# Moving VectorE work of two state-space layers to ScalarE, GpSimd and TensorE, and halving the score slots of a softmax attention

**Profile.** One profiled execution on the slowest core, in us unless ns is written; L12 is line 12 of the kernel. 1 busy time (PEld: TensorE's weight loads), 2 busy tenths in 40 slices (PEclk: granted clock), 3 DMA queues, 4 the chain that ended last, 5 costly groups with the idle time before them and its releaser, 6 DMA issues. The chain is left out here.

```text
span 3743.0 us, 37707 instructions
## 1 busy us (share of the span) xinstructions
PE 2739.5 (73%) x10772; PEld 1434.4 (38%) x10772; DVE 2808.4 (75%) x3415; ACT 2088.2 (56%) x3166; POOL 1719.0 (46%) x1213
## 2 busy tenths in 40 slices
PE   5875677787787787368777788747686776866775
PEld 4554344444444444122222322214343444434443
DVE  2443599999999999656566665428999999989996
ACT  1333576777777777124444444427675765756763
POOL 0000267867767769500000000005767767677686
PEclk8998788898898899668888888867797887978888
DMA  2011101101101101064233333020011101011011
GB/s 82 23 34 60 39 24 46 51 29 46 51 29 46 51 29 43 31 107 69 50 59 63 63 45 63 18 71 23 34 40 45 63 23 62 31 47 60 27 53 51
DMA packets 102175, 176.56 MB, mean 47 GB/s; under 512 B 10517, under 2 KB 89149, under 8 KB 92894
## 3 DMA queue, kind: packets, MB, share of 16 engines
q1 hardware_dynamic: 97759, 161.69, 16.3%
q0 software_dynamic: 4224, 12.59, 1.0%
HBM read 139.70 MB, written 34.14 MB: 46 GB/s over the span
## 5 line engine op out<-in xcount | busy, mean ns | idle before, releaser
L998 POOL TENSOR_TENSOR l_h<-l_h,l_c_all 128x512 f32<-128x512 f32 x1024 | 1482.0, 1463 | 713.8 <-DVE l_h L929 692.4
L929 DVE TENSOR_TENSOR_SCAN l_h<-l_dA,l_ps_dbu 128x512 f32<-128x512 f32 x1024 | 1209.5, 1204 | 137.0 <-PE l_ps_dbu L1122 80.8
L1122 PE MATMUL l_ps_dbu<-ident,l_dub 128*128 128x128 f32 x4096 | 692.5, 303 | 280.0 <-DVE l_h L929 255.1
L800 ACT ACTIVATE l_dub<-l_duT,l_b_tok 128x512 f32<-128x512 f32 x1024 | 723.7, 712 | 283.0 <-PE l_ps_dbu L1122 282.9
L1122 PEld LDWEIGHTS l_ps_dbu<-ident,l_dub 128*128 128x128 f32 x4096 | 521.4, 154 | 779.0 <-DVE l_h L929 532.3
L814 ACT ACTIVATE l_dA<-l_dt,l_a_neg 128x512 f32<-128x512 f32 x1024 | 724.2, 711 | 0.2
L1109 PE MATMUL l_ps_y<-l_h,ident 128*128 128x512 f32 x1024 | 630.4, 703 | 105.3 <-DVE l_h L897 104.9
L1385 DVE TENSOR_REDUCE l_q_max<-l_ring 128x2 f32<-128x1024 f32 x256 | 312.6, 1224 | 291.4 <-PE l_ring L1662 290.7
L1547 ACT ACTIVATE l_probs<-l_ring 128x1024 f32<-128x1024 f32 x256 | 261.3, 1023 | 401.8 <-PE l_ring L1671 400.7
L897 DVE TENSOR_TENSOR l_h<-l_h 128x512 f32<-128x512 f32 x512 | 459.4, 900 | 26.3 <-POOL l_h L998 25.9
L958 POOL DMA_INDIRECT l_x_in<-x_dram,l_idx_x x32 | 33.2, 1037 | 899.1 <-DMA l_idx<-in_idx 886.0
(11 more groups left out here) (195 smaller groups left out, 2835.1 us busy)
## 6 DMA issues: line engine op xcount, KB each, us to landing
l_c_all<-c_rows_dram SPq DMA_DIRECT2D x64, 1024.0 KB, 4.8
l_res<-x_dram SPq DMA_DIRECT2D x24, 512.0 KB, 5.6
parts_dram<-l_parts SPq DMA_DIRECT2D x48, 256.0 KB, 2.7
l_qs<-parts_dram SPq DMA_DIRECT2D x48, 256.0 KB
l_ks<-parts_dram SPq DMA_DIRECT2D x48, 256.0 KB
l_x_in<-x_dram SPq DMA_DIRECT2D x16, 512.0 KB, 5.4
x_dram<-l_res SPq DMA_DIRECT2D x16, 512.0 KB, 2.9
su_cond_w<-in_cond_w SPq DMA_DIRECT2D x1, 5120.0 KB, 14.9
```

The source lines that it names most:

```text
L800: return act.activation(dub[:, n % 2, t, :], duT[:, p, t, :], ACT.Copy, scale=b_tok[:, p, t, n:n + 1])
L929: dve.tensor_tensor_scan(h[:, h_slot(s), :], dA[:, s % DA_RING, :], ps_dbu[:, dbu_slot(s), :], 0.0, ALU.mult, ALU.add).then_inc(scan_ok, 1)
L998: pool.tensor_tensor(h[:, h_slot(s), :], h[:, h_slot(s), :], c_all[:, (n // C_GROUP) % 2, n % C_GROUP, :], ALU.mult).then_inc(hc_ok, 1)
L1122: last = pe.transpose(ps_dbu[:, dbu_slot(s), t * P:(t + 1) * P], dub[:, n % 2, t, j * P:(j + 1) * P], ident[:])
```

**Timings so far.**

| what | value |
|---|---|
| time, median of 3 runs | 3747.55 us (3745.87 to 3753.39) |
| profiled execution: its own time, its span | 3744.64 us, 3743.0 us |
| busy over the span: PE, DVE, ACT, POOL | 2739.5, 2808.4, 2088.2, 1719.0 us |
| L852, DVE, layer norm's apply 128x256, x64 | 46.6 us |
| L881, DVE, softplus' maximum 128x512, x64 | 73.1 us |
| L864, DVE, scalar_tensor_tensor of the convolution, mean of one | 881 ns |
| L1385, DVE, row maximum of two heads 128x1024, x256 | 1224 ns each, idle ahead of it 291.4 us |
| L381, DVE, maximum over 128x512 from PSUM (layer L0) | 686 ns each |
| L1547, ACT, exponential of two heads 128x1024, x256 | 1023 ns each, idle ahead of it 401.8 us |
| L754, ACT, copy of 128x512 from PSUM | 586 ns each |
| a stretch of L3, 2900 to 3300 us: scans on DVE, mean of the pair add L897 | 171 scans, 1115 ns |

**Reference program.**

```python
def _mamba(xn, ...):                        # L1 and L3, DI=512, N=16 states
    xz = jnp.einsum('bsd,ed->bse', xn, in_proj_w)
    x_in, z = jnp.split(xz, 2, axis=-1)
    u = silu(causal depthwise conv of 4 taps over x_in)
    dt_r, B, C = jnp.split(jnp.einsum('bsd,ed->bse', u, x_proj_w), ...)
    dt = jax.nn.softplus(jnp.einsum('bsr,dr->bsd', dt_r, dt_proj_w) + dt_proj_b)
    A = -jnp.exp(A_log)
    def step(h, inp):
        dA = jnp.exp(dt_t[:, :, None] * A)
        h = h * dA + (dt_t * u_t)[:, :, None] * B_t[:, None, :]
        y = jnp.einsum('bdn,bn->bd', h, C_t)
        return (h, y)
    y = scan(step) + u * D_param
    return jnp.einsum('bsd,ed->bse', y * jax.nn.silu(z), out_proj_w)

def _L2_cond_ref(x, emb, src_mask, ...):    # per batch and head
    att = jax.nn.softmax(jnp.einsum('bnhl,bmhl->bnmh', q, k) + (1.0 - mask) * -1000000.0, axis=2)
    y = jnp.einsum('bnmh,bmhl->bnhl', att, v)
```

**Change tried.** In the state-space layers: layer norm's apply goes from VectorE to ScalarE (VectorE makes a small shift vector for it); softplus is computed as max(x, 0) + log(1 + exp(-|x|)), which drops VectorE's clip and adds an Abs on ScalarE; dt times u goes to GpSimd, and the gating by silu(z) from GpSimd to VectorE, where it takes the place of the skip term; the skip term u*D becomes a TensorE matmul with a diagonal matrix; and for one channel block in four (DIRECT) the pair isn't added on VectorE, but TensorE adds both states with a matmul each. The gate rows are loaded batch by batch. In the softmax attention the ring is four slots of one bank, and each matmul, maximum and exponential handles one head.

The diff, cut to its core:

```diff
+DIRECT = JB - 1
+ADDED = PAIRED - N // 2
+def adds_before(q):
+    return q // JB * (JB - 1) + min(q % JB, DIRECT)
...
+                def ln_apply(b):
+                    act.wait_ge(shift_ok, b + 1)
+                    for t in range(TB):
+                        last = act.activation(x_in[:, t, :], x_in[:, t, :], ACT.Identity, scale=rstd[:, t:t + 1], bias=shift[:, t:t + 1])
+                    last.then_inc(xn_ok, 1)
...
                 def dt_raw(b, j):
                     act.wait_ge(dt_mm, b * JB + j + 1)
-                    act.activation(dt_in[:, j, :], misc[:], ACT.Identity, bias=vec(vecs, L + "_dt_b")[:, j:j + 1]).then_inc(dti_ok, 1)
...
+                    act.activation(dt_in[:, j, :], misc[:], ACT.Identity, bias=vec(vecs, L + "_dt_b")[:, j:j + 1])
+                    act.activation(work[:, j, :], misc[:], ACT.Abs, bias=vec(vecs, L + "_dt_b")[:, j:j + 1]).then_inc(dti_ok, 1)
                 def softplus_exp(b, j):
-                    act.wait_ge(clip_ok, b * JB + j + 1)
-                    act.activation(work[:, j, :], work[:, j, :], ACT.Exp).then_inc(dt_exp, 1)
+                    act.wait_ge(dti_ok, b * JB + j + 1)
+                    act.activation(work[:, j, :], work[:, j, :], ACT.Exp, scale=-1.0).then_inc(dt_exp, 1)
                 def softplus_log(b, j):
                     act.wait_ge(dt_exp, b * JB + j + 1)
...
                 def prep_step(s, b, p):
-                    if s == 9: ln_rstd(b)
+                    if s == 8: ln_rstd(b)
+                    if s == 10: ln_apply(b)
...
-                    if s in (41, 43, 45, 47): softplus_exp(b, (s - 41) // 2)
-                    if s in (42, 44, 46, 48): softplus_log(b, (s - 42) // 2)
-                    if s in (54, 56, 58, 60): du_tok(b, p, (s - 54) // 2)
+                    if s in (40, 42, 44, 46): softplus_exp(b, (s - 40) // 2)
+                    if s in (41, 43, 45, 47): softplus_log(b, (s - 41) // 2)
...
-                def ln_apply(b):
+                def ln_shift(b):
                     dve.wait_ge(rstd_ok, b + 1)
-                    for t in range(TB):
-                        last = dve.tensor_scalar(x_in[:, t, :], x_in[:, t, :], moments[:, t, 0:1], rstd[:, t:t + 1], ALU.subtract, ALU.mult)
-                    last.then_inc(xn_ok, 1)
+                    dve.scalar_tensor_tensor(shift[:], moments[:, :, 0], -1.0, rstd[:], ALU.mult, ALU.mult).then_inc(shift_ok, 1)
...
-                def clip(b, j):
-                    dve.wait_ge(dti_ok, b * JB + j + 1)
-                    if j == 0:
-                        dve.wait_ge(u_ok, b * 2 + 1)
-                    dve.tensor_scalar(work[:, j, :], dt_in[:, j, :], 30.0, None, ALU.min).then_inc(clip_ok, 1)
-                def dt_max(b, p, j):
+                def softplus_sum(b, p, j):
                     dve.wait_ge(ln_ok, b * JB + j + 1)
-                    dve.tensor_tensor(dt[:, p, j, :], dt_in[:, j, :], work[:, j, :], ALU.max).then_inc(dt_ok, 1)
-                def dt_u(b, p, j):
-                    dve.wait_ge(dt_ok, b * JB + j + 1)
-                    dve.tensor_tensor(dt_in[:, j, :], dt[:, p, j, :], u[:, p, j, :], ALU.mult).then_inc(du_ok, 1)
-                def y_skip(b, p, j):
+                    dve.scalar_tensor_tensor(dt[:, p, j, :], dt_in[:, j, :], 0.0, work[:, j, :], ALU.max, ALU.add).then_inc(dt_ok, 1)
+                def y_gate(b, p, j):
                     dve.wait_ge(sum_ok, b * PAIRED + PAIRED - JB + j + 1 + CREDIT)
                     if j == 0:
                         dve.wait_ge(out_mm, b * OUT_PARTS + 1)
-                    dve.scalar_tensor_tensor(y[:, j, :], u[:, p, j, :], vec(vecs, L + "_D")[:, j:j + 1], ps_y[:, j, :], ALU.mult, ALU.add).then_inc(y_ok, 1)
+                        dve.wait_ge(u_ok, b * 2 + 2)
+                    dve.tensor_tensor(y[:, j, :], ps_y[:, j, :], z[:, p, j, :], ALU.mult).then_inc(y_ok, 1)
...
                 def add_states(b, s):
-                    if s // JB % 2:
+                    if s // JB % 2 and s % JB != DIRECT:
...
-                        if s // JB % 2:
-                            dve.wait_ge(add_ok, b * PAIRED + pair_of(s)[0] - JB + 1 + CREDIT)
+                        if s // JB % 2 and s % JB == DIRECT:
+                            dve.wait_ge(sum_ok, b * PAIRED + pair_of(s)[0] - JB + 1 + CREDIT)
+                        elif s // JB % 2:
+                            dve.wait_ge(add_ok, b * ADDED + adds_before(pair_of(s)[0]) - (JB - 1) + 1 + CREDIT)
                         else:
...
-                def silu_gate(b, p, j):
-                    if j == 0:
-                        pool.wait_ge(u_ok, b * 2 + 2)
-                    pool.wait_ge(y_ok, b * JB + j + 1)
-                    pool.tensor_tensor(y[:, j, :], y[:, j, :], z[:, p, j, :], ALU.mult).then_inc(yg_ok, 1)
+                def dt_u(b, p, j):
+                    pool.wait_ge(dt_ok, b * JB + j + 1)
+                    pool.tensor_tensor(dt_in[:, j, :], dt[:, p, j, :], u[:, p, j, :], ALU.mult).then_inc(du_ok, 1)
...
                         pool.wait_ge(scan_ok, b * UNITS + s + 1 + CREDIT)
                         pool.tensor_tensor(h[:, h_slot(s), :], h[:, h_slot(s), :], c_all[:, (n // C_GROUP) % 2, n % C_GROUP, :], ALU.mult).then_inc(hc_ok, 1)
+                        if has_prep and s in (43, 45, 47, 49): dt_u(b + 1, 1 - p, (s - 43) // 2)
...
+                for j in range(JB):
+                    dt_u(0, 0, j)
                 batches(pool, body)
-                for j in range(JB):
-                    silu_gate(B - 1, (B - 1) % 2, j)
...
-                    if s in (53, 55, 57, 59): du_turn(b, (s - 53) // 2, after_post)
-                def sum_states(b, s):
+                    if s in (55, 57, 59, 61): du_turn(b, (s - 55) // 2, after_post)
+                def skip_term(b, p, j):
+                    if first(b):
+                        if j == 0:
+                            pe.wait_ge(diag_ok, 1)
+                    else:
+                        pe.wait_ge(y_ok, b * JB - JB + j + 1)
+                    pe.matmul(ps_y[:, j, :], diag_d[:, j, :], u[:, p, j, :], start=True, stop=False, skip_group_check=True)
+                def sum_states(b, p, s):
                     n, j = s // JB, s % JB
                     if n % 2:
                         q, s0 = pair_of(s)
-                        if q < JB and not first(b):
-                            pe.wait_ge(y_ok, b * JB - JB + j + 1)
-                        pe.wait_ge(add_ok, b * PAIRED + q + 1 + CREDIT)
-                        pe.matmul(ps_y[:, j, :], ident[:], h[:, h_slot(s0), :], start=(q < JB), stop=(n == N - 1), skip_group_check=True).then_inc(sum_ok, 1)
+                        if q < JB:
+                            skip_term(b, p, j)
+                        if j == DIRECT:
+                            pe.wait_ge(hc_ok, b * UNITS + s + 1 + CREDIT)
+                            pe.matmul(ps_y[:, j, :], ident[:], h[:, h_slot(s0), :], start=False, stop=False, skip_group_check=True)
+                            pe.matmul(ps_y[:, j, :], ident[:], h[:, h_slot(s), :], start=False, stop=(n == N - 1), skip_group_check=True).then_inc(sum_ok, 1)
+                        else:
+                            pe.wait_ge(add_ok, b * ADDED + adds_before(q) + 1 + CREDIT)
+                            pe.matmul(ps_y[:, j, :], ident[:], h[:, h_slot(s0), :], start=False, stop=(n == N - 1), skip_group_check=True).then_inc(sum_ok, 1)
...
 GU = 2 * TB
 V_COLS = P // GH
-RING = 2
+RING = 4
...
                         pair, t = i // TB, i % TB
-                        act.wait_ge(exp_mm, b * PAIRS * TB + i + 1)
-                        if i % GU == 0 and not (first(b) and i < 2 * GU):
-                            act.wait_ge(pv_ok, b * GROUPS + i // GU - 1)
-                        act.activation(probs[:, pair % GH, :, t, :], ring[:, n % RING, :, :], ACT.Exp).then_inc(exp_ok, 1)
-                        n += 2 if i < HALF_USES or has_next else 1
+                        for half in range(2):
+                            act.wait_ge(exp_mm, b * HEAD_USES + 2 * i + half + 1)
+                            if i % GU == 0 and half == 0 and not (first(b) and i < 2 * GU):
+                                act.wait_ge(pv_ok, b * GROUPS + i // GU - 1)
+                            act.activation(probs[:, pair % GH, half, t, :], ring[:, n % RING, :], ACT.Exp).then_inc(exp_ok, 1)
...
-                def max_scores(b, p, u, slot):
+                def max_scores(b, p, u, half, slot):
                     pair, t = u // TB, u % TB
-                    if u == 0:
+                    if u == 0 and half == 0:
                         pe.wait_ge(stack_ld, (b + 1) * 16 * 13)
-                    for i in range(2):
-                        hd = 2 * pair + i
-                        last = pe.matmul(ring[:, slot, i, :], qs[0:MAX_AT, p, hd, t * P:(t + 1) * P], ks[0:MAX_AT, p, hd, :], start=True, stop=True)
-                    last.then_inc(s_mm, 1)
-                def exp_scores(b, p, u, slot):
```

(94 more changed lines are left out.)

64 lines of the change are left out of this document (32 added, 32 removed).

**Outcome.** Change in run time: -4.6%.

The kernel after takes 3576.3 us (median of 4 runs, 3575.32 to 3587.08) against 3750.5 us before on the same chip: a ratio of 0.954, 95% interval 0.951 to 0.957, about 174 us less.

What follows compares the result with a forecast made beforehand. VectorE was taken to set the pace in the state-space layers, with TensorE becoming fullest after the change. From 3748 us, 200 for those layers and 55 for the softmax attention were subtracted: about 3490 us, range 3400 to 3600.

Steps and rivals of the forecast that it cites:

- state-space term: State-space layers L1 and L3: 12 and 13 us less a batch, eight batches each, 200 us in all.
- strongest way to a slower kernel: State-space layers: ScalarE and TensorE lose their lead, denser TensorE gets lower clock; 5 us a batch, about 3830 us; slower 0.05.
- A tiny shift vector: Layer norm in the state-space layers: the only work coming back to VectorE against about 20 us a batch removed.
- softplus' last step: Softplus on VectorE, state-space layers: falls from 1.14 us to about the convolution's 0.88, saving 1.0 us a batch.
- dearer adds: Pair adds on VectorE in L3 cost more than L1's 0.77 us, leaving VectorE at 127 us a batch there.
- TensorE becomes the fullest engine: State-space layers: 12 more float32 matmuls a batch add 15 us, putting TensorE at 122 us in L1, 125 in L3.
- ScalarE stays below that: State-space layers: ScalarE, at 99 us a batch plus eight small activations, stays less full than TensorE.
- softmax term: Softmax attention, L2: one-bank slots take back about half of TensorE's 110 us idle, 50 to 60 us over the layer.

**Why the prediction held, and where a step of it failed.**

I forecast 3490 us, 260 us less, as 200 from the two state-space layers and 50 to 60 from the softmax attention. 3576 lies in the range, but the two terms missed in opposite ways: 71 and 87 us between first and last scan or exponential. That the total still fell inside is in part luck: the range ended at 3600 us, and with the softmax attention's gain as small as forecast (55 instead of 96 us) the time would by this sum have been some 3617. The main cause of the 174 us is the softmax attention's four one-bank slots, which alone took 96 us from the kernel before (3655.1 us); the new softplus with dt times u on GpSimd took 64 more (3591.0), the other moves but one 68 more (3522.8), and the last one, layer norm's apply on ScalarE, gave 54 back (3576.3).

**The state-space term was mis-sized.** The step was that VectorE loses about 20 us of work a batch in L1 and 23 in L3 and that 12 to 13 us of it are saved; 3.7 and 6.5 were. The table is worked out from the traces, from the starts of the scans and VectorE's instructions, as means over the second to seventh batch of each layer ("units 0 to 7" runs from the start of scan 0 to that of scan 8):

| us a batch | L1 before | L1 after | L3 before | L3 after |
|---|---|---|---|---|
| length | 140.1 | 136.4 | 153.7 | 147.2 |
| VectorE idle | 8.4 | 20.1 | 12.3 | 23.8 |
| VectorE working | 131.7 | 116.4 | 141.3 | 123.4 |
| idle in units 8 to 15 | 2.8 | 7.5 | 3.5 | 7.4 |
| idle in units 40 to 47 | 0.0 | 4.7 | 0.0 | 4.8 |
| units 0 to 7 | 15.4 | 14.3 | 21.5 | 17.5 |
| units 8 to 15 | 18.3 | 20.1 | 18.5 | 20.0 |
| units 40 to 47 | 18.5 | 19.6 | 18.5 | 19.8 |
| units 48 to 55 | 18.7 | 14.6 | 18.1 | 13.9 |

VectorE did lose 15 and 18 us of work. But 12 us a batch came back as waits, and 9 of them in the units whose work was moved: 8 to 15 (layer norm's apply) and 40 to 47 (softplus) are longer than before. The softplus moves paid even so. Layer norm's apply didn't: with it taken back to VectorE, and all else of the change kept, the kernel ran in 3522.8 us instead of 3576.3, and units 8 to 15 took 16.8 us instead of 20.1 (L1) and 20.0 (L3). VectorE must first make the shift; ScalarE stands in its queue for it and then does the four applies ahead of the next dA; TensorE, which waits for ScalarE's rows, comes late to its burst of matmuls. In the fourth batch of L1 VectorE waits 1.8, 0.5, 2.7 and 1.8 us in a row there; with the apply back it is 0.8 us ahead of scan 13 instead of 2.7, and the last 1.8 stay. TensorE had stood for 4.2 us, and its granted clock was then 0.50 for 3.4 us, in which a skip matmul took 1.91 us instead of 1.02; with the apply back the clock stayed at 1.00 there in all twelve batches looked at. In the kernel before it was low there too, 0.53 to 0.68 between scans 11 and 14, but in L1 VectorE waited 2.1 us ahead of scans 12 to 14 instead of 5.0.

The prediction's strongest way to a slower kernel was this one, in half: engines that wait in order for the new steps and lose their lead. It cost 12 us a batch where 15 to 18 us were taken off, so the kernel still got faster. The other half, a lower clock for a denser TensorE, did not come: over the stretches shown the clock rose, in L1 from 0.87 to 0.95 and in L3 from 0.83 to 0.89.

**"A tiny shift vector" was wrong.** It takes 1.22 us in the 14 batches in which GpSimd multiplies at that moment and 0.16 us in the two in which it doesn't (the first of each layer), while the apply that it replaces took 2.3 us in the kernel that has it on VectorE (four, of 0.40 us or, one of them, 1.35). The tile view of the shift in the kernel after, with minimum, median and maximum in ns:

```profile
L877 DVE SCALAR_TENSOR_TENSOR l_shift<-l_moments,l_rstd x16: 163/1222/1226, 371.3 to 3303.4; 128x4 f32<-128x4 f32 x16
```

In the fourth batch of L1 it runs from 860.34 to 861.56 us, while two multiplications on GpSimd run from 858.21 to 861.55: both end together, as in all 14. The Trainium skill, "SBUF — State Buffer", section "SBUF: two separate sides", calls the port pair that VectorE and GpSimd share an exclusive lock, held for the whole instruction, which a VectorE instruction with two SBUF inputs needs while GpSimd reads SBUF; the trace agrees, 163 against 1222 ns for the same four columns.

**The mean of a group is not what one instruction costs.** I priced the clip, dt times u and the pair adds at their means, and let softplus' last step fall from 1.14 to 0.88 us; it stayed, at 1.17 over the whole run. Those means hold time behind GpSimd, and when one instruction goes the next one may pay it: the convolution's rose from 0.88 to 0.95 us. Putting the 128 pair adds back cost 87 us in their row, 0.68 each. The pair adds of L3 before, 2700 to 3400 us, show the spread (minimum, median, maximum):

```profile
L897 DVE TENSOR_TENSOR l_h<-l_h x145: 657/666/6939, 2710.4 to 3398.4; 128x512 f32<-128x512 f32 x145
```

The median is 0.67 us, not the mean of 1.1 that I took for L3's "dearer adds": two long ones a batch lift it, in unit 7 and in unit 63, the last (worked out from the traces). The one in unit 63 took 6.5 us before and after, and its unit 11.2. The one in unit 7 fell, mostly from 6.9 to 3.7 us, but not because pairs were taken away: with every pair back on VectorE it is 3.5.

**"TensorE becomes the fullest engine" failed.** In L1's stretch it was busy 325 of 400 us, 110 us a batch, not 122, and VectorE 340. The matmuls of the direct pairs took 0.59 us an instruction there and the skip matmuls 0.75, two instructions to a matmul, at a granted clock of 0.95 against 0.87. With every pair back on VectorE, 8 matmuls a batch fewer on TensorE and 8 adds more on VectorE, the kernel took 3573.6 us, the same, which a gain and a loss that cancel would give too; with all skip matmuls left out it gained 37 us where their 64 times 1.23 us would be 79, and with them only issued 8 units later 18 us. Its total alone doesn't set the pace; the place of its bursts does in part.

**"ScalarE stays below that" was true of totals and missed the point.** ScalarE's timeline of the kernel after around units 41 to 44 of a batch of L1, and VectorE's below it (L793 copies x, L794 is the new Abs, L802 its logarithm):

```profile
933.37 0.68 ACT L793 ACTIVATE l_conv_in<-l_misc,vecs 128x512 f32<-128x512 f32 x1
933.94 0.68 ACT L794 ACTIVATE l_work<-l_misc,vecs 128x512 f32<-128x512 f32 x1
934.51 0.63 ACT L802 ACTIVATE l_work<-l_work 128x512 f32<-128x512 f32 x1
935.03 0.72 ACT L837 ACTIVATE l_dA<-l_dt,l_a_neg 128x512 f32<-128x512 f32 x1
...
938.00 0.68 ACT L793 ACTIVATE l_conv_in<-l_misc,vecs 128x512 f32<-128x512 f32 x1
```

```profile
935.95 1.22 DVE L946 TENSOR_TENSOR_SCAN l_h<-l_dA,l_ps_dbu 128x512 f32<-128x512 f32 x1 [0.81 <-ACT l_dA L837]
937.68 1.22 DVE L946 TENSOR_TENSOR_SCAN l_h<-l_dA,l_ps_dbu 128x512 f32<-128x512 f32 x1 [0.50 <-ACT l_dA L837]
...
940.59 1.22 DVE L946 TENSOR_TENSOR_SCAN l_h<-l_dA,l_ps_dbu 128x512 f32<-128x512 f32 x1 [1.11 <-ACT l_dA L837]
```

ScalarE has no gap here (the rows left out are dA tiles, scaled rows and one exponential): two units take it 4.63 us (933.37 to 938.00), and VectorE's scans follow at 4.64 (935.95 to 940.59). The Abs (line 794) is 0.57 of that; what it alone costs wasn't run. The softplus moves as a whole paid all the same: with them alone on top of the slots the kernel fell from 3655.1 to 3591.0 us, and its units 48 to 55 from 18.7 to 15.1 us in L1.

**The softmax term was too small, and its reason was the smaller part.** The slots alone took 96 us from the kernel before. I took back half of TensorE's idle time, with the 110 us of a 550 us stretch for the whole layer's, and none of its busy time. Scaled to the layer's 769 and 676 us, idle fell from 152 to 116 us, less than forecast, and busy from 617 to 560. By this estimate the second is the clock: the granted clock of the layer, a mean of its levels of 1.2 and 2.4 GHz, went from 0.83 to 0.92, and 617 x 0.83 / 0.92 is 557. TensorE also stood less, 17% of the layer instead of 20%; that this raised the clock is argued, not shown. The Trainium skill, "TensorE: Matmul & The Clock Gate", section "A second HAM failure mode: psum-queue depth-cycling", tells of short idles between groups of matmuls that cycle through PSUM banks and pull the clock down; the traces agree in direction, though no run here changed the idles alone.

**What stays open.** The step that moves the skip term to TensorE, the gate from GpSimd to VectorE and one pair in four to TensorE, and loads the gate rows batch by batch gave 68 us with the apply on VectorE (63 by the ratios), and its parts weren't separated there. Much of it lies in units 0 to 7, 1.1 us a batch in L1 and 4.0 in L3, where the gate had run on GpSimd. In L3 most of the 4.0 is the long pair add of unit 7: it took 6.9 us with the slots and softplus moves alone, 3.7 with this step too, and 3.5 in the kernel after with every pair back on VectorE, so the direct pairs aren't its cause. That it is the gate is argued from the place, not shown. Whether the direct pairs, worth nothing in after, are worth something with the apply back on VectorE wasn't run.

**What to carry to other kernels.**

The fullest engine of this pipeline was at 94%, and less work on it bought only what its neighbours could keep up with unit by unit: look at the ring depths (here 3 units to TensorE, 8 to ScalarE) and at what each neighbour's queue holds in the units where the work lands, not at totals. Be wary of a move in which the relieved engine must first make an operand for the other, as with the shift: here two handshakes and a small instruction cost 54 us more than the four full ones. Look at TensorE's granted clock in the units behind a new wait. Price a VectorE instruction by minimum, median and maximum, since its mean may be time spent behind GpSimd.

**What the hardware showed that I had not expected.**

- A VectorE instruction on 128x4 took 1.22 us beside GpSimd's multiplications (14 times) and 0.16 us without (twice); a 128x256 apply 0.40 or 1.36.
- One wait of 4.18 us on TensorE was followed by 3.4 us at a granted clock of 0.50, in which the transposes took 1.01 us instead of 0.60: a wait of ScalarE for VectorE came back as slower matmuls.
- In L3 two pair adds a batch took 6.9 and 6.5 us where the median is 0.67; in the kernel after it was mostly 3.7 and 6.5.
- TensorE was granted more clock in each of the three changed layers (L1 0.87 to 0.95, L2 0.86 to 0.91, L3 0.83 to 0.89 in the stretches shown), so that 192 more matmuls left its busy time over the span where it was, 2739.5 and 2743.9 us.
